# A post-norm attention and feed-forward layer on eight cores: two PSUM accumulators read in one VectorE addition, and bias and residual summed ahead of the projection

### What does this kernel compute?

```python
def _L0_attn_ref(hidden_states, basis_w, core, head_residual, v_w, v_b, o_w, o_b):
    ...
    y = att @ v                                  # causal softmax, 16 heads of 64
    y = y.transpose(0, 2, 1, 3).reshape(B, T, C)
    y = y @ o_w.T + o_b
    return y
def _L0_ffn_ref(x, w1, b1, w2, b2):              # 1024 -> 4096 -> 1024, binarized weights
    ...
x = L0_attn_hidden_states
x = _layernorm(x + _L0_attn_ref(x, ...), axis=-1)
x = _layernorm(x + _L0_ffn_ref(x, ...), axis=-1)
```

### Which lines change?

Where bias and residual are added, four half-width additions per tile (PSUM plus bias, then plus the residual, for each 512 columns) become two full-width ones: first the residual plus the bias, both in SBUF, without a wait for TensorE, then the 1024 columns of pSW plus that sum. In the feed-forward tail the two PSUM tiles become halves of one tile, and the two additions of 512 columns become one of 1024.

```diff
--- before.py
+++ after.py
@@ -190,8 +190,9 @@
     pS3 = pSX[:, 0:512]
     pS4 = pSX[:, 512:1024]
     pO = psum("pO", [128, 1024], F32)
-    pF1 = psum("pF1", [128, 512], F32)
-    pF2 = psum("pF2", [128, 512], F32)
+    pFW = psum("pFW", [128, 1024], F32)
+    pF1 = pFW[:, 0:512]
+    pF2 = pFW[:, 512:1024]
     SBK = [(pS, pS2), (pS3, pS4)]
     SBKW = [pSW, pSX]
     _b2 = [pF1, pF2]
@@ -813,23 +814,19 @@
                          inc="pe" if p == c.PAIRS - 1 else None)
             ym = P.c("pe")
             ub = ubuf[par]
-            for coh in range(c.NH):
-                srcp = pS if coh % 2 == 0 else pS2
-                gname = "pS" if coh % 2 == 0 else "pS2"
-                P.op("vector", lambda e, ub=ub, coh=coh, srcp=srcp: e.tensor_add(
-                    ub[:, c.W5 * coh:c.W5 * (coh + 1)], srcp[:, 0:c.W5],
-                    ob_b[:, c.W5 * coh:c.W5 * (coh + 1)]),
-                    waits=[("pe", ym), (f"d_xr{par}", st_["xr_load"][par]),
-                           ("dve", u_free[par]),
-                           ("d_wn3", pre.get("wn_done3", 0) if par else 0)],
-                    inc="dve")
-                P.op("vector", lambda e, ub=ub, coh=coh, par=par: e.tensor_add(
-                    ub[:, c.W5 * coh:c.W5 * (coh + 1)],
-                    ub[:, c.W5 * coh:c.W5 * (coh + 1)],
-                    xres[par][:, c.W5 * coh:c.W5 * (coh + 1)]),
-                    waits=[("dve", P.c("dve"))], inc="dve")
-                setg(gname, "dve", P.c("dve"))
+            P.op("vector", lambda e, ub=ub, par=par: e.tensor_add(
+                ub[:, 0:C], xres[par][:, 0:C], ob_b[:, 0:C]),
+                waits=[(f"d_xr{par}", st_["xr_load"][par]),
+                       ("dve", u_free[par]),
+                       ("d_wn3", pre.get("wn_done3", 0) if par else 0)],
+                inc="dve")
             st_["xr_free"][par] = P.c("dve")
+            if C <= 1024:
+                P.op("vector", lambda e, ub=ub: e.tensor_add(
+                    ub[:, 0:C], pSW[:, 0:C], ub[:, 0:C]),
+                    waits=[("pe", ym), ("dve", P.c("dve"))], inc="dve")
+            setg("pS", "dve", P.c("dve"))
+            setg("pS2", "dve", P.c("dve"))
             ud = P.c("dve")
             a = emit_ln([ub[:, c.W5 * i:c.W5 * (i + 1)] for i in range(c.NH)],
                         [x2[:, tt, c.W5 * i:c.W5 * (i + 1)]
@@ -1017,14 +1014,9 @@
                       ("dve", u_free[par]),
                       ("d_wn3", pre.get("wn_done3", 0) if par else 0),
                       ("d_wn2", pre.get("wn_done2", 0) if par else 0)]
-                for nh in range(c.NH):
-                    sb_ = pF1 if nh == 0 else pF2
-                    P.op("vector", lambda e, gtt=gtt, nh=nh, sb_=sb_,
-                         ub=ub: e.tensor_add(
-                             ub[:, c.W5 * nh:c.W5 * (nh + 1)],
-                             sb_[:, 0:c.W5],
-                             x2[:, gtt, c.W5 * nh:c.W5 * (nh + 1)]),
-                         waits=uw if nh == 0 else [], inc="dve")
+                P.op("vector", lambda e, gtt=gtt, ub=ub: e.tensor_add(
+                    ub[:, 0:C], pFW[:, 0:C], x2[:, gtt, 0:C]),
+                    waits=uw, inc="dve")
                 u2d = P.c("dve")
                 setg("pF1", "dve", u2d)
                 setg("pF2", "dve", u2d)
```

### What did one profiled run look like?

One profiled execution on the slowest core, in us unless ns is written; L12 is line 12 of the kernel. 1 busy time (PEld: TensorE's weight loads), 2 busy tenths in 40 slices (PEclk: granted clock), 3 DMA queues, 4 the chain that ended last, 5 costly groups with the idle time before them and its releaser, 6 DMA issues.

```text
span 3665.9 us, 37005 instructions; the slowest of 8 cores (3634.9 to 3665.9 us)
## 1 busy us (share of the span) xinstructions
PE 2235.0 (61%) x12667; PEld 1217.6 (33%) x12698; DVE 1219.4 (33%) x2058; ACT 1131.3 (31%) x1647; POOL 92.5 (3%) x158
## 2 busy tenths in 40 slices
PE   1211566756767667675656567665768577675665
PEld 0000233434343333433334343433334243432443
DVE  2455425242333323233252424243242422233100
ACT  0233213412435116461123023332235225462210
POOL 1111000000000000000000000000000000000000
PEclk9555677778778778887777777877779788887877
DMA  6899322322232221312223222321222211212233
GB/s 130 235 264 247 97 58 68 97 72 60 73 88 66 84 64 44 92 47 83 66 68 100 82 58 80 97 81 58 74 65 86 76 53 61 84 57 69 78 106 103
DMA packets 331550, 327.27 MB, mean 89 GB/s; under 512 B 16621, under 2 KB 304365, under 8 KB 331370
## 3 DMA queue, kind: packets, MB, share of 16 engines
q1 hardware_dynamic: 302362, 303.80, 27.7%
q0 software_dynamic: 29008, 21.11, 4.1%
HBM read 310.96 MB, written 25.17 MB: 92 GB/s over the span
## 4 chain that ended last, share of the span: by engine, by line
PE 44%; DMA 21%; DVE 15%; ACT 10%; issue 7%; POOL 1%; DVEq 0%; SPq 0%; ACTq 0%; POOLq 0%
PE pF L979 12%; PE pSX L924 10%; DMA sw2b<-sw2scr 9%; DMA sw1b<-sw1scr 5%; ACT Pp L697 5%; PE pO L714 4%; PE pO L584 4%; PE pSW L806 3%; PE pSW L656 3%; DMA sw2scr<-x2T 3%; PE pO L719 3%; DVE bnsc L778 2%; DMA sw1scr<-x2T 2%; DVE lrec L726 2%; PE pSX L656 2%
## 5 line engine op out<-in xcount | busy, mean ns | idle before, releaser
L979 PE MATMUL pF<-hbuf,sw2b 128*128 128x256 bf16 x4096 | 652.2, 315 | 207.3 <-DMA sw2b<-sw2scr 200.2
L924 PE MATMUL pSX<-x2T,sw1b 128*128 128x256 bf16 x4096 | 512.7, 284 | 155.1 <-DMA sw1b<-sw1scr 135.1
L979 PEld LDWEIGHTS pF<-hbuf,sw2b 128*128 128x128 fp8e4 x4096 | 436.7, 111 | 422.4 <-issue 302.5
L924 PEld LDWEIGHTS pSX<-x2T,sw1b 128*128 128x128 fp8e4 x4096 | 386.8, 101 | 281.3 <-issue 212.2
L670 DVE SCALAR_TENSOR_TENSOR pSW<-pSW,masks 128x512 f32<-128x512 f32 (+1 forms) x128 | 72.4, 566 | 908.1 <-PE pSW L661 908.1
L940 ACT ACTIVATE hbuf<-pSX,b1c_s,al1c 128x256 bf16<-128x256 f32 x512 | 287.0, 563 | 258.8 <-PE pSX L924 258.5
L697 ACT ACTIVATE Pp<-pSW,negmc 128x1024 bf16<-128x1024 f32 x256 | 284.8, 1112 | 206.3 <-DVE pSW L676 88.5
L656 PE MATMUL pSW<-qp,latd 64*128 64x512 bf16 x320 | 139.5, 436 | 320.8 <-ACT Pp L697 166.9
L714 PE MATMUL pO<-Pp,Vt 128*65 128x512 bf16 (+3 forms) x640 | 269.3, 421 | 82.1 <-ACT Pp L704 80.0
L719 PE MATMUL pO<-Pp,Vt 128*65 128x512 bf16 (+3 forms) x640 | 257.4, 402 | 0.0
L697 ACT ACTIVATE Pp<-pSX,negmc 128x1024 bf16<-128x1024 f32 x192 | 213.2, 1111 | 62.4 <-PE pO L719 62.2
(11 more groups left out here) (108 smaller groups left out, 2185.5 us busy)
## 6 DMA issues: line engine op xcount, KB each, us to landing
sw2b<-sw2scr SPq DMA_DIRECT2D x512, 256.0 KB, 2.7
sw1b<-sw1scr SPq DMA_DIRECT2D x128, 512.0 KB, 4.1
xres<-hs SPq DMA_DIRECT2D x32, 512.0 KB, 4.6
out<-outb SPq DMA_DIRECT2D x32, 512.0 KB, 2.7
xT<-hsT POOLq DMA_DIRECT2D x16, 512.0 KB, 7.4
hbuf<-w1n SPq DMA_DIRECT2D x16, 512.0 KB, 8.6
hbuf<-w1t SPq DMA_DIRECT2D x16, 512.0 KB, 9.7
y2t<-w1t SPq DMA_DIRECT2D x16, 512.0 KB, 10.6
```

The lines of the kernel that those rows point to most:

```text
L924: bank=bank, toff=toff: e.matmul(bank[:, 0:HF], sw1b[par][:, k, 128 * cl:128 * cl + 128], x2T[:, k, toff:toff + HF], start=(k == 0), stop= ...
L979: stp=stp: e.matmul(bank[:, boff:boff + HF], sw2b[par][:, hcl, 128 * dc:128 * dc + 128], hbuf[:, hc, :], start=stt, stop=stp),
```

### What were the times without the change?

| quantity | value |
|---|---|
| time, median of 2 runs | 3673.23 us (3670.47 to 3676.0) |
| profiled execution, its time | 3667.49 us |
| profiled execution, span of its slowest core | 3665.9 us |
| spans of the 8 cores | 3634.9 to 3665.9 us |
| TensorE matmul busy | 2235.0 us (61%) |
| VectorE busy | 1219.4 us (33%) |
| ScalarE busy | 1131.3 us (31%) |
| mean granted TensorE clock, this core | 0.771 |
| chain that ended last: PE, DMA, DVE, ACT, issue | 44%, 21%, 15%, 10%, 7% |
| idle time of TensorE before the transposes of L848, put down to the cast x2b L841 | 258.5 us in 32 waits |

### Faster or slower?

The kernel now needs 1.4% less time.

The kernel after the change takes 3616.47 us (median, 3610.86 to 3650.92) beside 3674.22 us for the kernel before (3670.47 to 3680.31) measured with it. The ratio is 0.9858, with a 95% interval from 0.9833 to 0.9882: of 3674.22 us that is 52 us less (43 to 61), a clear gain of 1.4%. The medians alone differ by 57.8 us; the times of the changed kernel scatter more than those of the kernel before, and I reason with the ratio. The longest, 3650.92 us, is an execution in a slower state, with a lower granted clock on one die, and the ratio leaves it out.

What follows compares the result with a forecast made beforehand. The prediction took a serial chain across engines, projection matmuls through VectorE to transposes and the next tile's matmuls, as the bound where the change acts. Savings of 40 + 3 + 2 = 45 us gave 3628 us, range 3606 to 3650 us.

Steps and rivals of the forecast that it cites:

- What bounds the stage: Projection tiles: a serial chain across engines sets the pace; 1.66 us comes off each tile whose other addition fits under the matmuls.
- Length of the new addition: Full-width addition behind the projection matmuls: 1.22 us, with 0.1 us of handover 1.33 us from its start to the statistics.
- The first tile of a chunk: VectorE's queue is the limit there; two additions take about 2.6 us instead of 2.98: 0.4 us saved, 3 us in 8 chunks.
- the forecast 43 us: Projection additions: 40 us from tiles two to four of each chunk (24 x 1.66) plus 3 us from the first tiles.
- The feed-forward tail: One addition of 1.22 us replaces two of 0.685 us: 32 x 0.1 us is 3 us, part hidden, 2 us counted.
- I expect the clock to behave as before, with no gain or loss from it: TensorE's idle stretch only shrinks from 7.77 to about 6.1 us, so its clock adds or costs nothing.
- The prediction's path to a slower kernel: TensorE's granted clock falls from 0.77 to 0.745; its 1610 us of the chain grow by 54 us, to about 3682 us.

### Why was the prediction right, and what it missed?

**What bounds the stage: right.** The prediction took the stage as a chain from projection matmuls through VectorE to the transposes, with TensorE idle meanwhile. Main cause of the gain: of the three microseconds of additions between the matmuls and the layer norm's statistics, 1.66 us per tile moved under the matmuls or vanished (2.99 to 1.33 us), and TensorE's idle time before the transposes fell by just that (7.77 to 6.11 us). Summed and averaged over the cores, these waits went from 260.3 to 216.6 us. With one more addition put behind the matmuls they were 259.2 us and the gain was gone (ratio 1.0012 instead of 0.9858).

**What the gain is made of: left open by the prediction, settled by two runs.** The change both widens the additions and takes residual plus bias out from behind the matmuls. With wide additions that both stayed behind, the ratio was 0.9947 and the waits shrank by 10.7 us; with residual and bias ahead and every addition in halves, the ratio was 0.9856, all of the gain, and the waits shrank by 41.3 us. It is the order that pays: most of the gain, with the width worth about 2 us of waiting.

**Length of the new addition: right.** 1.22 us and 0.1 us of handover were forecast; 1.225 us and 0.10 us were measured. The Trainium skill, "VectorE: DVE Perf Modes", in its section on the TRN2 errata, gives a float32 tensor_tensor of N columns as (N + 151) / 0.96 ns, measured there at 512 and 2048 columns. For 1024 this gives an estimate of 1224 ns, and the trace agrees (1217 to 1226 ns for the additions that read PSUM).

**The first tile of a chunk: right.** There VectorE comes straight from the feed-forward tail and both additions stay on the path. 0.4 us was forecast, 2.98 to 2.65 us measured. Only the count was slightly off: the first chunk has no tail ahead of it, so 25 tiles, not 24, save 1.66 us. 25 x 1.66 + 7 x 0.33 is 43.8 us, the forecast 43 us and the measured 43.7 us.

**The feed-forward tail: too large for one tile, without effect.** The prediction set one addition of 1.22 us against two of 0.685 us and took 0.1 us per tile, 3 us in 32 tiles, of which it counted 2. But two independent half-width additions overlap, the second starting 0.60 us after the first, and the statistics start only 0.06 us sooner (1.46 to 1.40 us). 32 x 0.06 us is 2 us at most. With the joined addition of the tail alone the ratio was 0.9998 (0.9968 to 1.0028), so the times don't show even these.

**"I expect the clock to behave as before, with no gain or loss from it": wrong, and the step that failed.** The shorter idle stretch left TensorE's clock at 1.2 GHz for less of the work behind the last tile. From its transposes to the next second feed-forward matmul 14.58 us pass instead of 15.42, with the same instructions, 5.9 us in seven chunks, and the clock is at full again 9.48 us after the first transpose instead of 11.07 us. No run changed the clock alone, but with both wide additions behind the matmuls, where the wait is 7.44 us, the stretch took 14.15 us where the clock came back after 8.6 us and 15.58 us where it came back after 11.5 us. The Trainium skill, "TensorE: Matmul & The Clock Gate", section "What's actually happening", says that the gate goes by how busy the engine has been recently, between half and full rate; the trace agrees in kind, 0.50 and 1.00 being the levels seen. The prediction's path to a slower kernel, in which TensorE rests less and its mean granted clock falls to 0.745, had the wrong sign: the mean granted clock of a core was 0.771 to 0.777 before and 0.773 to 0.784 after. About half of that rise is arithmetic. The cores' mean went from 0.7735 to 0.7776. The waits for the cast lost 34.6 us a core in which the clock was at 0.50, and 9.1 us in which it was at 1.00; taking these out of spans of 3655 us makes it 0.7755 without any matmul being faster.

**The sum.** 43.7 us from the waits, 5.9 us from the clock behind the last tile and at most 2 us from the tail are 51.6 us, beside 52 us (43 to 61) measured; 45 us and 3628 us were forecast, and the range of 3606 to 3650 us held. The clock term is shown by the trace and not by the times, whose interval would also admit the waits alone, and the forecast 45 us. That the terms meet 52 us so closely is partly luck. In the profiled executions the cores' mean span fell by 56.1 us (3654.9 to 3598.8), and waits and clock term are 49.6 us of it. Most of the remaining 6.5 us lies in the attention stages between the chunks' tiles, from the second feed-forward matmul to the next wait for the cast. Over the six kernels profiled these add up to 2204 to 2212 us, without a pattern that follows the edits, so what made this remainder stays open.

### What carries over to other kernels?

When a matmul result gets several terms added, add those that don't depend on it first, into the destination, while TensorE works, and leave one addition behind the matmul; first see that VectorE idles there, for where it is the late engine (the first tile here, 2.65 us with either order of the wide additions) the move itself saves nothing. Read the price from start to start in the timeline, not from the sum of durations: joining two independent half-width additions into one saved 0.06 us, where the durations would give 0.15; taking one dependent full-width addition off the chain saved 1.33 us. When an idle stretch of TensorE gets shorter, look also at how long the matmuls behind it run at the lower clock, and at many places, since single ones differ.

### What did the runs show of the hardware?

- A VectorE addition that depends on the one before it started 0.80 us after it, an independent one 0.60 us after it, both behind an addition of 0.69 us: additions that don't depend on each other overlap by about 0.09 us, dependent ones have a gap of about 0.1 us.
- One addition over 1024 float32 columns of PSUM took 1225 ns, over SBUF alone 1217 ns: reading two halves of a PSUM tile in one instruction cost 8 ns more.
- Shortening TensorE's idle stretch by 1.66 us, from 7.77 to 6.11 us, shortened the unchanged matmul stretch behind the last tile by another 0.84 us, as a mean of 56 places, as the clock came back to full 1.6 us sooner after the first transpose (9.48 us instead of 11.07).
- With 7.44 us of idle time (both wide additions behind the matmuls) the stretch fell into two groups: 14.15 us in 15 of 56 places, where the clock was back after 8.6 us, and 15.58 us in the other 41, where it was back after 11.5 us. A mean over such places hides that.
